# Moving the second norm and its quantisation from the attention slots into the feed-forward tiles

## The edit

The second norm, its scale and the quantised rows of a tile are no longer made in the slot in which the tile's x1 is made. x1 alone is stored to DRAM; the feed-forward part loads it again (`xl`), GpSimd applies the norm four tiles ahead (it was a ScalarE activation), and VectorE and ScalarE find the scale, round and cast three tiles ahead. xq is transposed straight from SBUF and no longer passes through DRAM. Tiles 0 to 3 are normed in slots 28 to 31. In the seam, `attention_out(31)` comes before the first `hidden`, and the projection of tile 31 stands after the first gate/up unit of tile 1.

```diff
@@ sync engine @@
+            def load_norm(t, four):
+                if t > 3:
+                    done = held(sp, t - 3)
+                    sp.wait_ge(z_out, 1)
+                    sp.wait_ge(z_out, done)
+                sp.dma_start(xl[:, four, :], x1_d[t.value]).then_inc(xl_in[four], 16)
+
+            def turn_xq(t, four, two):
...
+                sp.dma_start_transpose(xq_b[:, four], xq[:, two, :]).then_inc(xq_b_in[four], 16)
...
-                if t.a or 2 <= t.c < NS - 2:
-
-                    load_tile(t + 2, (t.c + 2) % 4)
+                if t.a or t.c < NS - 4:
+                    load_norm(t + 4, t.c % 4)
+                if t.a or t.c < NS - 2:
+                    load_res2(t + 2, (t.c + 2) % 4)
                 if t.a or t.c < NS - 1:
                     for half in range(2):
                         turn_hid(t, half, t.c % 4, t.c % 2)
+                if t.a or t.c < NS - 3:
+                    turn_xq(t + 3, (t.c + 3) % 4, (t.c + 1) % 2)
@@ GpSimd @@
+            def norm2_apply(four, two):
+                nc.gpsimd.tensor_scalar(z[:, two, :], xl[:, four, :], mv2[:, four, 0:1], rstd2[:, four:four + 1],
+                                        ALU.subtract, ALU.mult).then_inc(z_out, 1)
...
             def step(t):
-                if t.a or t.c < NS - 2:
-                    steps_of(t + 2, (t.c + 2) % 4)
+                if t.a or t.c < NS - 4:
+                    norm2_root(t + 4, t.c % 4)
+                if t.a or t.c < NS - 3:
+                    steps_of(t + 3, (t.c + 3) % 4)
+                if t.a or t.c < NS - 4:
+                    norm2_apply(t.c % 4, t.c % 2)
@@ TensorE @@
-            pe.wait_ge(x1_out, 30)
-            project_o(31, OX)
...
                         gate_up(t + 1, u, nxt)
+                    if peeled == 0 and u == 0:
+                        pe.wait_ge(x1_out, 30)
+                        project_o(31, OX)
@@ ScalarE, slots @@
-                if s >= 6:
-                    normalised(s - 6)
...
-                if s >= 6:
-                    rounded(s - 6)
...
-                if s >= 6:
-                    cast_xq(s - 6)
+                if s >= 29:
+                    rounded(Lin(s - 29), s - 29, (s - 29) % 2)
+                    cast_xq(Lin(s - 29), s - 29, (s - 29) % 2)
@@ ScalarE, step(t), between and after its silus @@
                     silu(t + 1, 2, nxt)
-                if first:
-                    rounded(31)
+                if ahead:
+                    rounded(t + 3, (t.c + 3) % 4, 1 - two)
                 if more:
                     silu(t + 1, 3, nxt)
-                if first:
-                    cast_xq(31)
+                if ahead:
+                    cast_xq(t + 3, (t.c + 3) % 4, 1 - two)
@@ VectorE, slots @@
-                if 5 <= s < 31:
-                    norm2(s - 5)
...
-                if s >= 6:
-                    step_of(s - 6)
@@ VectorE, seam @@
+            attention_out(NS - 1)
             hidden(Lin(0), 0, 0, OX)
-            attention_out(NS - 1)
             hidden(Lin(0), 1, 0)
-            step_of(26)
             hidden(Lin(0), 2, 0)
-            step_of(27)
             first_sum(28, PJ)
-            norm2(28)
             first_sum(29, OX)
-            norm2(29)
             hidden(Lin(0), 3, 0)
             hidden_scale(Lin(0), 0, 0)
-            step_of(28)
             first_sum(30, PJ)
-            norm2(30)
-            step_of(29)
-            first_sum(31, OX)
-            norm2(31)
@@ VectorE, step(t) @@
                     for u in range(FU):
+                        if u == 3 and normed:
+                            dve.wait_ge(ln2_step, count((t + 4) * 2 + 1))
                         hidden(t + 1, u, (t.c + 1) % 2)
-                        if not t.a and t.c == 0 and u < 2:
-                            step_of(30 + u)
+                        if u == 3 and normed:
+                            norm2_aggregate(t.c % 4)
+                        if not t.a and t.c == 0 and u == 1:
+                            first_sum(31, OX)
+                        if u == 0 and (t.a or t.c < NS - 3):
+                            step_of(t + 3, (t.c + 3) % 4, (t.c + 1) % 2)
+                        if u == 2 and normed:
+                            norm2(t + 4, t.c % 4)
                     hidden_scale(t + 1, (t.c + 1) % 4, (t.c + 1) % 2)
```

## The program it belongs to

```python
# x: (8, 512, 512), ctx: (8, 120, 512), 16 heads of 32, inner width 2048
x = x + xattn(layernorm(x), ctx, ctx, mask, Wq, bq, Wk, bk, Wv, bv, Wo, bo)   # softmax over 120 keys
x = x + ffn(layernorm(x), w_gate, w_up, w_down)

def ffn(x, w_gate, w_up, w_down):
    gate = silu(bitlinear(x, w_gate))
    up = bitlinear(x, w_up)
    return bitlinear(gate * up, w_down)

def bitlinear(x, w):      # rows quantised to 255 steps by their largest magnitude, weights to -1, 0, 1
    return act_quant(x) @ weight_quant(w).T
```

## The kernel as it stood

| | before |
|---|---|
| measured time (median of 3) | 763.74 us |
| profiled execution, its own time | 766.77 us |
| its span in the profile | 765.0 us |
| PE busy | 726.2 us (95%) |
| DVE busy | 574.0 us (75%) |
| ACT busy | 508.5 us (66%) |
| POOL busy | 242.7 us (32%) |
| gate/up matmuls (L815, L817), mean | 383 ns, x1009 |
| hid product (L1315) / its maximum (L1318) | 688 ns / 686 ns, x128 each |
| silu gate (L1023) | 677 ns, x128 |
| rounding / cast of hid (L1030 / L1038) | 1230 ns / 1148 ns, x62 each |

### Profiler output for the unedited kernel

One profiled execution on the slowest core, in us unless ns is written; L12 is line 12 of the kernel. 1 busy time (PEld: TensorE's weight loads), 2 busy tenths in 40 slices (PEclk: granted clock), 3 DMA queues, 4 the chain that ended last, 5 costly groups with the idle time before them and its releaser, 6 DMA issues.

```text
span 765.0 us, 13072 instructions
## 1 busy us (share of the span) xinstructions
PE 726.2 (95%) x4118; PEld 414.0 (54%) x4146; DVE 574.0 (75%) x1235; ACT 508.5 (66%) x712; POOL 242.7 (32%) x340
## 2 busy tenths in 40 slices
PE   5898989999999999999988699999999999999997
PEld 4655567667666676676644344444444444444443
DVE  6787868988988989888766666666666666667664
ACT  2688547667676776675755866667776666776663
POOL 4555746566666665644353100000000000000000
PEclk9999989999999999999999999999999999999999
DMA  9868224453453544437395324565444555544442
GB/s 319 315 230 286 84 77 137 146 173 117 159 168 128 177 137 148 152 97 242 111 307 194 110 65 111 109 125 123 112 109 108 110 116 123 120 109 104 117 107 83
DMA packets 126791, 112.17 MB, mean 147 GB/s; under 512 B 87967, under 2 KB 93087, under 8 KB 126743
## 3 DMA queue, kind: packets, MB, share of 16 engines
q1 hardware_dynamic: 126455, 111.56, 49.9%
q10 hardware_dynamic: 288, 0.00, 0.0%
HBM read 63.80 MB, written 27.28 MB: 119 GB/s over the span
## 4 chain that ended last, share of the span: by engine, by line
PE 82%; DVE 7%; POOL 5%; ACT 3%; issue 2%; DMA 0%; ACTq 0%; POOLq 0%; DVEq 0%
PE bank L831 14%; PE bank L817 13%; PE bank L815 13%; PE bank L680 12%; PE bank L746 9%; PE bank L726 3%; PE bank L694 3%; PE bank L659 3%; PE bank L662 3%; PE bank L730 3%; PE bank L649 2%; DVE part L1154 2%; PE bank L715 2%; POOL x_in L526 1%; PE bank L708 1%
## 5 line engine op out<-in xcount | busy, mean ns | idle before, releaser
L817 PE MATMUL bank<-w_tern,xq_b 128*128 128x512 bf16 x512 | 196.0, 383 | 2.5 <-DVE x L1195 1.5
L815 PE MATMUL bank<-w_tern,xq_b 128*128 128x512 bf16 x497 | 190.3, 383 | 7.4 <-DVE hid L1315 7.4
L1315 DVE TENSOR_TENSOR hid<-bank,gate 128x512 f32<-128x512 f32 x128 | 88.1, 688 | 103.1 <-ACT gate L1023 103.1
L1023 ACT ACTIVATE gate<-bank,s_gu 128x512 f32<-128x512 f32 x128 | 86.6, 677 | 94.9 <-PE bank L817 94.9
L831 PE MATMUL bank<-w_tern,hid_t 128*128 128x512 bf16 x499 | 128.9, 381 | 0.7
L931 ACT ACTIVATE probs<-bank 128x512 f32<-128x512 f32 x128 | 66.1, 604 | 67.4 <-PE bank L715 67.4
L622 POOL TENSOR_TENSOR s_gu<-x_b,w_mean 128x2 f32<-128x2 f32 x32 | 6.2, 195 | 302.2 <-DMA x_b<-x_d 302.2
L1318 DVE TENSOR_REDUCE hmax<-hid 128x1 f32<-128x512 f32 x128 | 87.8, 686 | 4.4
L815 PEld LDWEIGHTS bank<-w_tern,xq_b 128*128 128x128 bf16 x512 | 50.5, 99 | 74.0 <-issue 14.6
L1154 DVE TRANSPOSE_TENSOR_REDUCE part<-bank 128x16 f32<-128x512 f32 x128 | 80.2, 683 | 5.6 <-PE bank L698 5.6
L817 PEld LDWEIGHTS bank<-w_tern,xq_b 128*128 128x128 bf16 x512 | 50.5, 99 | 60.6 <-issue 2.2
(11 more groups left out here) (111 smaller groups left out, 1260.1 us busy)
## 6 DMA issues: line engine op xcount, KB each, us to landing
w_abs<-in_w_all SPq DMA_DIRECT2D x24, 512.0 KB, 5.2
w_raw<-in_w_all SPq DMA_DIRECT2D x24, 512.0 KB, 5.2
x_d<-x SPq DMA_DIRECT2D x32, 256.5 KB, 2.7
x_b<-x_d SPq DMA_DIRECT2D x32, 256.5 KB, 3.0
x_in<-in_x SPq DMA_DIRECT2D x32, 256.0 KB, 3.0
x_res<-in_x SPq DMA_DIRECT2D x32, 256.0 KB, 3.1
out_y<-y_out SPq DMA_DIRECT2D x32, 256.0 KB, 2.1
w_d<-w_t SPq DMA_DIRECT2D x24, 256.0 KB, 5.5
```

The costliest lines, as they stand in the source:

```text
L815: nc.tensor.matmul(gates[:], xq_b[:, four, c, :], w_tern[:, unit_place(u), c, :], start=(c == 0), stop=(c == KC - 1))
L817: mm_ = nc.tensor.matmul(ups[:], xq_b[:, four, c, :], w_tern[:, unit_place(FU + u), c, :], start=(c == 0), stop=(c == KC - 1))
L1023: nc.scalar.activation(gate[:, u % 2, :], (where or GB[u % 2])[:], ACT.Silu, scale=s_gu[:, four, 0:1])\
L1315: nc.vector.tensor_tensor(hid[:, two, cols], (where or UB[u % 2])[:], gate[:, u % 2, :], ALU.mult)\
```

## Forecast, written ahead of the run

TensorE was taken to bound both long stages. From 763.7 us, minus 11 (8 of waits and 2 of half-rate matmuls in the seam, 1 in the attention slots) plus 5 in the feed-forward part gave 758 us, range 750 to 767.

## Timing with the edit

Change in run time: -1.6%.

The change makes the kernel faster: 751.59 us (median of 4 runs, 750.01 to 752.8) against 763.69 us (763.42 to 764.32), a ratio of 0.9839 with a 95% interval of 0.9816 to 0.9863, so about 12 us. The prediction of 758 us had the side right, but forecast a gain of 5.7 us; 751.59 us lies within its range of 750 to 767.

A forecast was written before the change was run, and what follows sets the result against it.

The forecast's parts named there:

- the seam: Between attention and feed-forward parts: about 8 of 12.3 us of TensorE waits back, plus 2 us of half-rate matmuls.
- the price in the feed-forward part: Feed-forward tiles: about 0.2 us over TensorE's tile, over 26 tiles plus 5 us; other new work should hide.
- the ring: Feed-forward loop from hq through ScalarE and VectorE to the next rounding: 9.7 us today, about 10.55 with bn_stats and aggregate.
- The way to the other side: Feed-forward part: the ring 0.6 us too long, 28 tiles cost 17 us against 10 gained, 771 us; chance of slower 0.15.
- The attention slots: Attention part: moving VectorE and ScalarE work out of the slots buys almost nothing inside them; 1 us allowed.

## Review

### Why the prediction was right on the side and wrong on the size

**The main cause.** The gain is made in the seam between the attention part and the feed-forward part, where TensorE waited for hid products (gate times up), the reciprocals of the softmax and the attention output att_hi, all queued on VectorE and ScalarE behind the norms, roundings and casts of tiles 26 to 31. From the last attention slot's matmuls that subtract the maximum to the first matmuls of a down product, the seam fell from 45.65 to 33.11 us, which is 12.5 us against a measured gain of 12.1 us. TensorE's waits between these two marks fell from 12.35 us (1.53, 2.14, 1.95, 3.12, 0.22, 0.62 and 2.77) to 3.44 us (0.73, 1.72 and 0.99): 8.9 us. The first of them, 1.53 us, is of another kind: VectorE's sum there waited 2.45 us for a residual addition on GpSimd, not for a norm. The rest, 12.5 - 8.9 = 3.6 us, is the same matmul work at a better clock: seam less waits is 33.3 us before and 29.7 us after, and the granted clock from 392 to 442 us is 0.92 before and 1.00 after. The prediction gave the seam 8 us of waits and 2 us of half-rate matmuls: right in its mechanism, 0.9 us too small in the waits and 1.6 us too small in the clock. The low clock also reached 1.2 us beyond the seam: behind the first down product the kernel before took 322.9 us, and kernels with its feed-forward tiles and the full clock there 321.7 us. The table of ScalarE's groups from 392 to 442 us before the change shows what stood in the way:

```profile
L944 ACT ACTIVATE z<-z,consts,rq 128x512 f32<-128x512 f32 x7 | 5.7, 810 | 7.8 <-DVE rq L1216 7.8
...
L951 ACT ACTIVATE xq<-z,consts 128x512 bf16<-128x512 f32 x7 | 5.0, 714 | 0.1
L938 ACT ACTIVATE z<-x,nmr,rstd 128x512 f32<-128x512 f32 x6 | 4.7, 805 | 2.0 <-POOL nmr L568 2.0
```

That is 15.4 us of ScalarE; after the change 4.5 us (three roundings and three casts, where the prediction expected one or two) are left in the same stretch. The strongest evidence is a kernel that moved nothing: with these norms for tiles 26 to 31 cut to 8 of 512 columns, the rest of their quantisation left out, and the seam in the new order, it took 751.90 us, the full change 751.59 us. An instruction here waits for all those ahead of it even when its own inputs are ready, as TensorE, VectorE and ScalarE show before the change (start, length):

```profile
403.14 1.57 PE L730 MATMUL bank<-probs,ones 120*32 120x512 f32 x8
...
406.75 0.69 DVE L1315 TENSOR_TENSOR hid<-bank,gate 128x512 f32<-128x512 f32 x1 [3.64 <-ACT gate L1023]
...
408.08 0.70 DVE L1177 TRANSPOSE_TENSOR_REDUCE rden<-bank 128x16 f32<-128x512 f32 x1
...
403.15 0.81 ACT L944 ACTIVATE z<-z,consts,rq 128x512 f32<-128x512 f32 x1 [0.35 <-DVE rq L1216]
403.99 0.72 ACT L951 ACTIVATE xq<-z,consts 128x512 bf16<-128x512 f32 x1
404.73 1.28 ACT L1023 ACT_TABLE_LOAD   x1
406.03 0.69 ACT L1023 ACTIVATE gate<-bank,s_gu 128x512 f32<-128x512 f32 x1
```

The reciprocal chain of the last slot started at 408.08 us on VectorE although its matmuls had ended at 404.7, because the hid product ahead of it waited until 406.75 us for its gate, and the gate stood on ScalarE behind a rounding, a cast and a table load of 1.28 us. The Trainium skill, "TensorE: Matmul & The Clock Gate", section "Architectural detail: the array is 16× 32×32, not 1× 128×128", says that ScalarE and VectorE take their instructions strictly first in, first out. The trace agrees, with the 3.4 us from 404.7 to 408.08 us.

**Work moved and order.** The prediction left the seam's new order (the last slot's reciprocals ahead of the first hid product, the projection of tile 31 later) without a price of its own. The kernel before with this order alone took 761.52 us, a ratio of 0.9958, about 3 us; the kernel after with the old order took 757.15 us, a ratio of 0.9882, 8 to 9 us. Within their intervals these times add up to the 12. In the seam's own account, read from one profiled execution each, the waits add up: 3.5 us less by the order alone, 5.3 us less by the moved work alone, 8.9 us less by both. The clock does not: seam less waits is 34.2 us with the order alone and 31.9 us with the work alone, both with clock lost in some stretch, and 29.7 us with both, where the clock never fell. With the norms of tiles 26 to 31 shortened instead of moved the times don't add up either: 5 to 6 us alone, about 3 us for the order alone, and 12 us together. In the old order the wait for att_hi grew from 1.9 to 3.6 us with them, and the new order takes that away.

**The step that failed: the price in the feed-forward part.** The prediction put it at 5 us. It saw a ring: hq, the scale of a tile's hid, ends on VectorE, ScalarE rounds and casts two halves with gates between, VectorE makes the last two hid products, their maxima and the small steps, and the next hq ends. It reckoned that the norm's bn_stats and aggregate, now inside, lengthen the ring to 10.55 us against TensorE's tile of 10.33. The ring is real and the placement is as it was described, but both lengths were mis-sized. In the trace after, ScalarE and VectorE show it without a gap (start, length):

```profile
603.94 1.24 ACT L1035 ACTIVATE hid<-hid,consts,hq 128x1024 f32<-128x1024 f32 x1 [0.57 <-DVE hq L1318]
...
599.47 0.69 DVE L1301 TENSOR_TENSOR hid<-bank,gate 128x512 f32<-128x512 f32 x1 [0.73 <-ACT gate L1028]
...
603.69 0.21 DVE L1318 TENSOR_SCALAR hq<-hrc,s_gu 128x1 f32<-128x1 f32 x1
...
609.86 0.69 DVE L1301 TENSOR_TENSOR hid<-bank,gate 128x512 f32<-128x512 f32 x1 [0.82 <-ACT gate L1028]
```

From the hid product of unit 2, the third of a tile's four gate/up units, to hq 603.69 - 599.47 = 4.22 us, from hq to the rounding 0.25, from the rounding to the next hid of unit 2 609.86 - 603.94 = 5.92: 10.39 us. TensorE's tile, from one down product to that of the next tile (602.48 to 612.84), is 10.36 us. The ring is over by 0.03 us here and not by 0.2 (from tile to tile hq comes 10.29 to 10.47 us apart, 10.38 us on average), and TensorE's waits from 470 to 730 us sum to 0.6 us. The whole price of the new work there is 0.7 us: 322.4 us from the first down product to the end, against 321.7 us in the kernels that left those tiles alone and had the full clock. With 0.7 instead of 5 the forecast would have been about 753.4 us. The error came from adding durations to steps and taking a difference of two sums of some ten microseconds each: the ring was put 0.16 us too long, and TensorE's tile, read from the starts of one pair of roundings, 0.03 us too short. Times 26 tiles that is the 5 us.

**How near the edge it is.** One more bn_stats of 0.69 us behind the third hid product of a tile, in the ring, made the tile 10.98 us on average and the kernel 769.28 us, 17.7 us slower; the same instruction behind the first hid product, outside the ring, left it at 752.28 us. The way to the other side that the prediction named, a ring 0.6 us too long that costs 17 us, is what that kernel shows (0.6 us a tile, 17.7 us), and the change stops just short of it.

**The attention slots** (one for each batch and group of four heads). The prediction gave them up to 1 us for the norms that leave them, and it is about half of one. From slot 7's maximum matmuls to the last slot's it is 284.06 us before (112.37 to 396.43) and 283.54 us after (109.14 to 392.68). All four profiled kernels with the norm of a tile in each of these slots take 283.92 to 284.06 us; all four that keep only the norms of tiles 0 to 3, in slots 28 to 31, take 283.54 to 283.58. VectorE lost about 13 points of load there and it bought no more than that, since TensorE is busy 100.00 us of the 100 from 200 to 300 us in both kernels.

### What to carry to other kernels

Where TensorE never waits in the long stages, look for the gain in the seam between them, and count what stands in the in-order queues ahead of the instruction that TensorE needs. Before work is put into a full stage, follow the loops from tile to tile across engines and compare their length with TensorE's tile; an engine's load says little: at 87% load VectorE took 0.69 us more a tile for 0.7 to 2 us in all, and at a place inside the loop the same instruction cost 17 us. If ring and tile come out within two or three tenths of a microsecond of each other, the difference of sums is too coarse for a forecast; take start-to-start distances from a timeline, or say that the sign is open.

### What the runs showed of the hardware

After one and the same wait TensorE's granted clock fell in some executions and not in others. From 100 to 110 us TensorE waits 2.6 us for w_mean in both profiled executions, which the change doesn't touch. The kernel before, then the kernel after, each from 105 to 110 us:

```profile
105.00:110.00 5.00, 5.00 (x15) 3.92 (x14) 0.69 (x1) 1.30 (x2) 0.00 (x0) 0.50 0.24 92
```

```profile
105.00:110.00 5.00, 5.00 (x33) 2.54 (x32) 2.73 (x6) 0.41 (x2) 2.19 (x2) 1.00 0.17 59
```

The first is at the lower of the two levels, 1.2 of 2.4 GHz. It puts everything behind it 2.5 us later: from the maximum matmuls of slot 6 to those of slot 7 it is 17.17 us in the kernel before (95.20 to 112.37) and 14.65 us in the kernel after (94.49 to 109.14). It happened in kernels with and without the moved work: from 105 to 110 us the clock was 0.51 in the kernel with one more bn_stats in the ring, which has the moved work, and 1.00 in the kernel before with the new order alone, which has not. The Trainium skill, "TensorE: Matmul & The Clock Gate", section "Wait — 56ns, not 53.3ns?", gives start-to-start distances of 426.7 ns for 512 columns at the low level and 215.7 ns at the high one; the trace agrees, with 0.43 us between gate/up matmuls at 405.04 and 405.47 us before the change and 0.22 us after 407.1. A stall can thus cost more than its own length, but does not in each execution: in the seam 12.35 us of waits took 3.6 us of clock with them, in the one execution of the kernel before that was profiled.
